# Attention scores from three pairs of four-byte parts, two heads at a time in the two halves of the array's rows, with a new order of the work and the setup inside it

## The edit

- q and k are split in two four-byte parts (float32r) instead of three bf16 parts. Three pairs of parts (high-high, high-low, low-high) of one head stand in 64 partitions: parts at rows 0, 16 and 48, the row maxima at 32 to 39, zeros in between. The even head of a pair lies in partitions 0 to 63, the odd one in 64 to 127.
- A score piece is now a pair of heads: four products over 64 rows each, in turn from the lower and upper half, each head into a bank of its own. The three score banks stay, and a pair takes two of them.
- The row maxima are turned and copied once for each half (two small products and two copies where there was one).
- GpSimd makes one low part instead of two further parts in three operations. The parts in DRAM are float32.
- Quantization no longer subtracts and adds back the weight (two of five full-width VectorE operations of each weight matrix). The preparation of the weights becomes pieces in the tables of order, with the first four parts of W_fc released before those of W_proj.
- 20 pieces `WU` are new: each is four 128-column products of the identity into bank 4, in the first step alone.
- All positions are new, and the first four and last four steps have shifts of their own for each group of work.

```diff
-Q_PART = (0, 0, 0, 1, 1, 2)
-K_PART = (0, 1, 2, 0, 1, 0)
-KR = HD * len(Q_PART)
+Q_PART = (0, 0, 1)
+K_PART = (0, 1, 0)
+PART_AT = (0, 16, 48)
+MAX_AT = 32
 MR = 8
+HR = 64
+PAIRS = H // 2
...
-    **places("S", [27.89, 28.8, 29.23, 29.32, 29.97, 30.47, 31.69, 31.75, 32.0, 33.47, 34.42, 34.8, 36.54, 37.77, 38.54, 39.92]),
-    **places("ST", [32.34, 33.36, 35.46, 36.69, 38.84, 39.67, 39.76, 41.72, 42.26, 42.34, 43.11, 43.59, 45.77, 45.9, 46.28, 46.37]),
+    **places("S", [27.91, 28.52, 31.11, 32.23, 32.95, 33.95, 37.86, 39.54]),
+    **places("ST", [35.37, 36.03, 39.1, 40.4, 41.78, 43.25, 45.18, 45.86]),
...
+        if u[0] in ("S", "ST"):
+
+            two = [SCORE_BANKS[(turns["s"] + e) % 3] for e in range(2)]
+            turns["s"] += 2
+            BANK[s, u], BEFORE[s, u] = two, [holder.get(bank) for bank in two]
...
-                    nc.gpsimd.tensor_tensor(qf[:, m], qf[:, m], qk_parts[:, 0, m], ALU.subtract).then_inc(q_step, 1)
-                    pool.wait_ge(q_step, 2 * (2 * s + i) + 1)
-                    nc.gpsimd.tensor_copy(qk_parts[:, 1, m], qf[:, m]).then_inc(q_step, 1)
-                    pool.wait_ge(q_step, 2 * (2 * s + i) + 2)
-                    nc.gpsimd.tensor_tensor(qk_parts[:, 2, m], qf[:, m], qk_parts[:, 1, m], ALU.subtract)\
+                    nc.gpsimd.tensor_tensor(qk_parts[:, 1, m], qf[:, m], qk_parts[:, 0, m].bitcast(F32), ALU.subtract)\
...
+            def setup(kind, i):
+                if kind == "WU":
...
+                    for j in range(4):
+                        mm(banks[4][:, j * P:(j + 1) * P], ident[:], ident[:])
+                    return
...
-                o = free_bank(s, ("S", h))
-                q, k = qs[s % 2], ks[s % 2]
-                for qt in range(NT):
-                    ins = mm(o[:, qt * S:(qt + 1) * S], q[0:KR, h, qt * P:(qt + 1) * P], k[0:KR, h])
-                return ins
+            def halves(s, u, left, right):
+
+                o = [None, None]
+                for t in range(NT):
+                    for e in range(2):
+                        if t == 0:
+                            o[e] = free_bank(s, u, e)
+                        rows = slice(HR * e, HR * (e + 1))
+                        ins = mm(o[e][:, t * S:(t + 1) * S], left[rows, u[1], t * P:(t + 1) * P], right[rows, u[1]])
+                return ins
...
-                    ins = mm(o[KR:KR + MR, S + qt * P:S + (qt + 1) * P], nmp[:, g % 2, qt], ident_b[:])
+                    for e in range(2):
+                        r = HR * e + MAX_AT
+                        ins = mm(o[r:r + MR, S + qt * P:S + (qt + 1) * P], nmp[:, g % 2, qt], ident_b[:])
...
-                for kt in range(NT):
-                    ins = mm(o[:, kt * S:(kt + 1) * S], k[0:KR + MR, h, kt * P:(kt + 1) * P], q[0:KR + MR, h])
-                return ins
+                return halves(s, ("ST", p), ks[s % 2], qs[s % 2])
...
-                    rows = banks[3][KR:KR + MR, S:2 * S].unsqueeze(1).to_broadcast([MR, 4, S])
-                    nc.scalar.activation(qs[b][KR:KR + MR, 4 * i:4 * i + 4], rows, ACT.Copy).then_inc(mrow_ready, 1)
+                    for e in range(2):
+                        r = HR * e + MAX_AT
+                        rows = banks[3][r:r + MR, S:2 * S].unsqueeze(1).to_broadcast([MR, 2, S])
+                        ins = nc.scalar.activation(qs[b][r:r + MR, 2 * i:2 * i + 2], rows, ACT.Copy)
+                    ins.then_inc(mrow_ready, 1)
...
-                link(nc.vector.tensor_scalar(q[:], q[:], QMAX, m, ALU.min, ALU.mult))
-                link(nc.vector.tensor_tensor(q[:], q[:], wf, ALU.subtract))
-                nc.vector.tensor_tensor(q[:], q[:], wf, ALU.add).then_inc(eff_ready, 1)
+                    nc.vector.tensor_scalar(q[:], q[:], QMAX, m, ALU.min, ALU.mult).then_inc(eff_ready, 1)
```

More of the change, by code:

```diff
@@ new lines @@
+    **places("MR", [30.55, 36.43, 39.48, 41.24]),
+    **places("ST", [35.37, 36.03, 39.1, 40.4, 41.78, 43.25, 45.18, 45.86]),
+    **places("PV", [38.41, 43.43, 45.14, 48.67]),
+    **places("TB", [43.56, 47.39, 48.92, 51.03]),
+    **places("CT", [-0.81]),
+    **places("FC", [1.83, 2.15, 3.58, 3.81]),
+    **places("PJ", [4.55, 5.33, 5.71, 5.92]),
+    **places("XT", [6.86]),
+    **places("A1", [7.83]),
+    **places("A2", [8.78]),
+    **places("ZT", [12.92]),
+    **places("QK", [15.09, 16.01]),
@@ L96 @@
-    **places("EX", [32.9, 33.18, 36.45, 36.88, 38.98, 39.31, 39.96, 41.3, 41.57, 41.76, 42.31, 42.44, 43.84, 43.97, 44.08, 44.56]),
-    **places("OV", [37.69, 41.95, 43.98, 48.01]),
+    **places("W", [-6.57]),
+    **places("CT", [-1.28]),
+    **places("GE", [1.97, 2.26, 3.17, 3.33]),
+    **places("XT", [6.66]),
+    **places("A1", [7.43]),
+    **places("LZ", [10.11]),
+    **places("ZT", [11.57]),
+    **places("ZH", [12.63]),
+    **places("QH", [15.18, 15.68]),
+    **places("GX", [20.27]),
@@ L98 @@
 }
 DVE_AT = {
[L100 to L110, removed]
@@ new lines @@
+    **places("NS", [28.89, 33.29, 35.98, 40.78]),
+    **places("NO", [44.83, 46.84, 48.79, 51.64]),
+    **places("SX", [-2.51]),
+    **places("CT", [-1.06]),
+    **places("HH", [2.18, 2.84, 3.33, 4.41]),
+    **places("X1", [6.04]),
+    **places("XT", [6.81]),
+    **places("RS", [8.44]),
+    **places("Y", [8.94]),
+    **places("BN", [9.21]),
+    **places("BA", [9.45]),
+    **places("LN", [9.76, 10.2, 10.27, 10.55]),
+    **places("NB", [10.94]),
+    **places("V", [19.0, 20.1]),
+    **places("GM", [20.22]),
@@ new lines @@
+    **places("GS", [20.84]),
+    **places("GT", [20.95]),
+    **places("BI", [23.47]),
+    **places("MA", [24.61, 25.68, 26.46, 27.05, 28.04, 28.62, 29.27, 29.7]),
+    **places("MZ", [25.1, 26.16, 27.12, 27.63, 28.41, 28.76, 29.31, 30.04]),
+    **places("SEL", [12.41, 14.13]),
+    **places("BX", [-0.32]),
+    **places("LR", [-19.52, -7.08, -6.23, -3.16, 7.72]),
+    **places("LP", [-9.19, -2.52, 1.38, 2.63]),
+    **places("QZ", [-62.42, -44.78]),
+    **places("LF", [-51.05, -35.83, -26.76, -13.48]),
@@ L125 @@
+    **places("AM", [-86.74, -81.27]),
+    **places("ZC", [-58.28]),
 }
 POOL_AT = {
[L127 to L135, removed]
+    **places("SU", [-7.61]),
+    **places("MU", [-7.12]),
+    **places("LS", [-4.29]),
+    **places("HL", [-0.15, -0.04, 5.36, 5.82]),
@@ L136 @@
+    **places("X2", [7.33]),
+    **places("ZL", [9.87]),
+    **places("QM", [12.46, 13.94]),
+    **places("AA", [44.77, 46.75, 48.23, 53.17]),
+    **places("WX", [3.47, 6.59]),
+    **places("AR", [-71.93, -56.19]),
 }
 SP_AT = {
[L138 to L142, removed]
-}
-FIRST_ONLY = ("HI", "LO", "LR", "BX", "WX", "SEL")
+    **places("X", [-13.2]),
+    **places("LG", [-6.3]),
@@ new lines @@
+    **places("WP", [21.04, 21.23]),
+    **places("RP", [22.15, 28.81]),
+    **places("OUT", [56.08]),
+}
+FIRST_ONLY = ("WU", "TF", "LA", "WF", "LB", "WT", "BT", "RT", "BC", "HF", "HP", "AM", "ZC", "QZ", "LF", "LP", "AR", "HI", "LR", "BX",
+              "WX", "SEL")
+GROUPS = {
+    "loads": ("X", "LG", "LS"),
+    "stencil": ("SU", "W", "MU", "SX", "CT"),
+    "hidden": ("FC", "GE", "HH", "HL"),
+    "project": ("PJ", "X1", "X2"),
+    "mix": ("XT", "A1", "RS", "A2", "Y"),
+    "norm": ("BN", "BA", "LN", "NB", "LZ"),
+    "turn": ("ZT", "ZH", "ZL"),
+    "heads": ("QK", "QH", "QM", "WP", "RP"),
+    "gates": ("V", "GM", "GX", "GS", "GT"),
+    "combine": ("CB", "MB", "BI"),
+    "experts": ("ME", "MA", "MZ"),
+    "scores": ("S", "MX", "MR", "NS", "CR"),
+    "shifted": ("ST", "EX"),
+    "values": ("PV", "OV", "TB"),
+    "sums": ("NO", "AA", "OUT"),
+}
@@ new lines @@
+SHIFT = {
+    "loads": {0: -0.16, 1: 7.7, 2: 4.4, 3: 0.34, 12: 10.17, 13: 1.91, 14: 10.27, 15: 10.32},
+    "stencil": {0: -6.26, 1: -0.31, 2: 0.17, 3: -1.29, 12: 0.42, 13: 1.05, 14: -1.85, 15: 0.28},
+    "hidden": {0: -1.55, 1: -0.64, 2: -1.25, 3: -2.29, 12: -0.02, 13: -0.82, 14: -1.54, 15: -1.66},
+    "project": {0: -0.58, 1: -0.9, 2: -1.14, 3: -2.06, 12: 0.23, 13: -0.87, 14: -0.63, 15: -0.5},
+    "mix": {0: -0.25, 1: -1.06, 2: -1.41, 3: -0.9, 12: -0.19, 13: 0.09, 14: 0.06, 15: -0.38},
+    "norm": {0: 0.35, 1: 0.07, 2: -1.28, 3: -0.12, 12: -0.32, 13: 0.2, 14: 1.26, 15: 0.96},
+    "turn": {0: -1.03, 1: -1.29, 2: -0.29, 3: 0.92, 12: 0.6, 13: 2.52, 14: 0.57, 15: 0.44},
+    "heads": {0: 0.59, 1: -0.73, 2: 0.28, 3: 0.41, 12: 0.39, 13: 1.93, 14: -0.06, 15: 2.89},
+    "gates": {0: -0.86, 1: -1.33, 2: -1.12, 3: -3.52, 12: -1.01, 13: -0.51, 14: -1.58, 15: 0.9},
+    "combine": {0: -1.1, 1: -1.56, 2: -0.85, 3: -1.09, 12: 0.24, 13: 0.76, 14: -0.68, 15: 0.58},
+    "experts": {0: -0.67, 1: -0.4, 2: 0.7, 3: -0.12, 12: 0.15, 13: 0.85, 14: 2.38, 15: 1.51},
+    "scores": {0: -0.54, 1: 0.03, 2: -0.03, 3: 0.1, 12: 0.07, 13: 0.14, 14: 1.16, 15: 1.24},
+    "shifted": {0: 0.4, 1: 0.2, 2: 0.25, 3: 0.2, 12: 0.1, 13: 1.1, 14: 1.41, 15: 1.53},
+    "values": {0: -0.61, 1: 0.01, 2: -0.43, 3: -0.36, 12: 0.48, 13: 0.85, 14: 0.9, 15: 1.85},
+    "sums": {0: -0.98, 1: 0.55, 2: 0.48, 3: -0.89, 12: 0.56, 13: 0.24, 14: 1.66, 15: 9.54},
```

(173 more changed lines are left out.)

438 lines of the change are left out of this document (239 added, 199 removed).

## The program it belongs to

```python
# x: (16, 256, 256)
h = lap(x)                                  # stencil with factors zX, zY, zR of the sequence
h = gelu(h @ fq(W_fc).T + 2*(h @ A_fc.T) @ B_fc.T + b_fc)        # 256 -> 1024
x = x + h @ fq(W_proj).T + 2*(h @ A_proj.T) @ B_proj.T + b_proj  # 1024 -> 256
# fq(w): scale = max|w| / 127; w + (clip(round(w/scale), -128, 127)*scale - w)
z = layernorm(x + relu(x @ W1[l] + b1[l]) @ W2[l] + b2[l]) * gamma[l] + beta[l]   # l: language of the sequence
q, k, v = split(z @ W_qkv + b_qkv)          # 16 heads of 16
att = softmax(q @ k.T / 4) @ v              # for each head, 256 x 256 scores
gate = softmax(z @ W_gate + b_gate)         # 8 experts, the two largest kept
x = x + att + sum_e combine[e] * (z @ W_experts[e] + b_experts[e])
```

## The kernel as it stood

| | before |
|---|---|
| median of 3 runs | 792.93 us |
| time of the profiled execution | 791.73 us |
| its span | 789.9 us |
| PE busy | 742.6 us (94%), 5700 instructions |
| PE weight loads busy | 593.6 us (75%) |
| VectorE busy | 584.2 us (74%) |
| ScalarE busy | 474.5 us (60%) |
| GpSimd busy | 377.2 us (48%) |
| chain that ended last | PE 85%, issue 6%, ACT 3%, DVE 2%, DMA 2% |

### Profiler output for the unedited kernel

The page is one execution under the profiler, slowest core; times in us unless marked ns, Lnnn a source line. Parts: engine busy times, 40 slices in busy tenths (PEclk is TensorE's granted clock), DMA queues, the critical chain, the costliest instruction groups (busy, mean ns, idle before and its releaser), DMA issues.

```text
span 789.9 us, 16765 instructions
## 1 busy us (share of the span) xinstructions
PE 742.6 (94%) x5700; PEld 593.6 (75%) x5700; DVE 584.2 (74%) x1562; ACT 474.5 (60%) x901; POOL 377.2 (48%) x431
## 2 busy tenths in 40 slices
PE   4963989999999999999999999999999999999895
PEld 2762969787887878797887878797878878787652
DVE  4865477877878697877777796878778786968672
ACT  1262436575757665675758566666757586666645
POOL 1326736374554546373655546363735555451301
PEclk9876899999999999999999999999999999999999
DMA  6520365427190816436270817355272807142520
GB/s 183 156 60 0 100 82 118 64 81 114 49 145 15 161 24 138 57 99 97 81 115 27 151 20 153 43 125 70 87 109 63 133 22 155 21 102 34 105 30 28
DMA packets 84427, 67.43 MB, mean 85 GB/s; under 512 B 29228, under 2 KB 77672, under 8 KB 84344
## 3 DMA queue, kind: packets, MB, share of 16 engines
q1 hardware_dynamic: 84344, 66.38, 43.7%
HBM read 49.56 MB, written 16.78 MB: 84 GB/s over the span
## 4 chain that ended last, share of the span: by engine, by line
PE 85%; issue 6%; ACT 3%; DVE 2%; DMA 2%; POOL 1%; SPq 1%; POOLq 0%; ACTq 0%; DVEq 0%
PE bank L613 79%; PE bank L715 3%; PE bank L708 2%; DMA ks<-qk_parts 1%; DMA wfc_n<-in_L_ffn_W_fc 1%; SPq L463 1%; ACT pts L912 0%; ACT wex_h L858 0%; PE bank L794 0%; ACT qs L908 0%; DVE wfc_l L985 0%; DVE wpj_l L989 0%; DVE amax L958 0%; ACT act_h L838 0%; ACT gel L846 0%
## 5 line engine op out<-in xcount | busy, mean ns | idle before, releaser
L1019 DVE TENSOR_REDUCE nm<-bank 128x2 f32<-128x512 f32 x256 | 169.7, 684 | 42.6 <-PE bank L613 42.5
L912 ACT ACTIVATE pts<-bank 128x512 f32<-128x512 f32 x256 | 140.4, 595 | 73.6 <-PE bank L613 71.2
L574 POOL TENSOR_TENSOR hid_l<-gel,hid_h 128x512 fp32r<-128x512 f32 x64 | 82.4, 1288 | 63.2 <-DVE hid_h L1068 63.2
L613 PE MATMUL bank<-wex_h,z_h 128*128 128x512 f32 x256 | 107.5, 420 | 0.0
L613 PE MATMUL bank<-wex_h,z_l 128*128 128x512 f32 x256 | 101.4, 396 | 0.0
L613 PE MATMUL bank<-wex_l,z_h 128*128 128x512 f32 x256 | 101.2, 395 | 0.0
L908 ACT ACTIVATE qs<-bank 8x1024 bf16<-8x1024 f32 x64 | 65.1, 1016 | 59.9 <-PE bank L613 59.1
L613 PE MATMUL bank<-ks,qs 96*128 96x256 bf16 x512 | 90.6, 274 | 1.3 <-ACT pts L912 1.1
L613 PE MATMUL bank<-qs,ks 104*128 104x256 bf16 x512 | 86.2, 275 | 2.1 <-ACT qs L908 1.6
L613 PE MATMUL bank<-act_h,wfc_h 128*128 128x256 f32 x256 | 76.2, 298 | 2.2 <-DVE act_l L1042 1.4
L1157 DVE SCALAR_TENSOR_TENSOR acc<-bank,cmb,acc 128x256 f32<-128x256 f32 x128 | 61.2, 478 | 22.8 <-PE bank L613 22.4
(11 more groups left out here) (175 smaller groups left out, 1915.6 us busy)
## 6 DMA issues: line engine op xcount, KB each, us to landing
qk_parts<-qk_parts_sb SPq DMA_DIRECT2D x64, 192.0 KB, 2.3
qs<-qk_parts SPq DMA_DIRECT2D x96, 128.0 KB, 4.4
ks<-qk_parts SPq DMA_DIRECT2D x96, 128.0 KB, 7.4
x<-in_x SPq DMA_DIRECT2D x16, 256.0 KB
wraw<-in_L_cond_W SPq DMA_DIRECT2D x64, 64.0 KB, 5.0
out<-acc SPq DMA_DIRECT2D x16, 256.0 KB, 2.6
up<-in_x SPq DMA_DIRECT2D x16, 128.0 KB
dn<-in_x SPq DMA_DIRECT2D x16, 128.0 KB
```

Source lines behind the costliest of these rows:

```text
L574: nc.gpsimd.tensor_tensor(hid_l[:, f], gel[:, i % 2], hid_h[:, f].bitcast(F32), ALU.subtract)\
L613: return pe.matmul(o, l, r, start=start, stop=stop)
L912: nc.scalar.activation(pts[:, (H * s + i) % PTS].rearrange("p a b -> p (a b)"), banks[BANK[s, ("ST", i)]][:], ACT.Exp).then_inc(pts_ready, 1)
L1019: nc.vector.tensor_reduce(nm[:, g % 2, :, q], banks[BANK[s, ("S", i)]][:].rearrange("p (q k) -> p q k", q=NT), AX.X, ALU.max, negate=True) ...
```

## Expected

The prediction took TensorE, busy without a gap from 120 to 740 us, to bound the kernel. From 793 us, 46 for scores and 5 for maxima were added and 30 for start and end taken off: 814 us, range 738 to 845.

## Measured

Change in run time: +6.3%.

The changed kernel takes 841.56 us (median of 4 runs, 838.99 to 845.52) against 792.73 us for the one before (4 runs beside it): the ratio is 1.063, with a 95% interval of 1.0605 to 1.0655. It is slower by 49 us. The profiled execution took 845.52 us.

What follows compares the result with a forecast made beforehand.

Steps and rivals of the forecast that it cites:

- A pair of heads alone costs 0.62 us all in: Score products on TensorE: a lone 64-row pair costs 0.09 + 0.43 + 0.10 = 0.62 us, against 0.44 before.
- The other way that the prediction allowed for: Alternating halves hide each other's weight loads: a pair costs 0.35 us, scores save 23 us, kernel about 745 us; faster 0.42.
- The scores cost 46 us more: Score products on TensorE: 256 pairs at 0.62 us instead of 0.44, 0.18 more each, add 46 us.
- The doubled turning of the maxima adds 5 us: Turning the row maxima once for each half: perhaps 5 us more.
- The start and the end give back 30 us: First 120 us: fewer quantizing operations, W_fc first and identity products give back about 28 us; shifted last steps 2.

## Review

### Why the prediction was right in direction and wrong in size

**The main cause.** The change made the kernel 49 us slower (841.56 against 792.73 us) for two reasons that add up. First, TensorE, which is busy without a gap in the middle, needs 45.78 us for a step instead of 43.77, some 28 us over 14 steps; 1.51 of those 2.01 us are the price of 64-row products between full-height ones, as the same kernel with the pairs' products run over all 128 rows ("full-height pairs" from here) has steps of 44.27 us and took 826.86 us. Second, the new order leaves more score work for the end: with one order for all steps (no shifts of the first and last four, the edge steps) and no identity products the kernel took 839.76 us and was still 18 us longer from the expert bias product (`bex`) of step 14 to the end, 15.5 of them behind the last expert product.

**A pair of heads alone costs 0.62 us all in: right.** The prediction took this from the one 64-row product of the old kernel, and assumed that a second half would hide wholly behind the first. The changed kernel shows 0.09 us on the product ahead, 0.43 for the four products and 0.11 on the one behind, 0.63 us. Running every pair twice adds only 0.23 us a pair, so the halves do stream side by side (four full-height products take 0.47 us, and four 64-row products of one half, in the old kernel cut to 64 rows, 0.54 with 0.11 from one to the next); 0.41 of the 0.63 us is going in and out. The other way that the prediction allowed for, a pair at 0.35 us since the halves hide each other's loads, is refuted by the same 0.63 us. In the Trainium skill, "TensorEngine Tiling (Array Packing)", section "Tiling Modes", it is stated that changing the tiling mode drains TensorE, while different tiles may load and multiply in parallel. By that rule a lone pair should pay at both borders and gain inside, and the trace agrees on both, with 0.09 and 0.11 us beside it and 0.22 to 0.23 us for four products. That page of the Trainium skill has in its section "Theoretical Speedup" the entry "Up to 2×" for a dimension of at most 64: true of the streaming here, and not of a lone pair.

**The scores cost 46 us more: the wrong size.** The prediction set 0.62 us against 0.44 and multiplied the difference by 256. The step grew by 2.01 us for its 16 pairs, 0.13 each and not 0.18, or 32 us over 16 steps. The 0.44 was read inside a run of score products and left out what these pay beside work of other shapes. One middle step, added up from the start of each product to the start of the next, shows it. The 64 score products took 6.80 us before, 7.21 in the changed kernel and 8.38 with pairs over all 128 rows; all the other products together took 36.97, 38.57 and 35.89 us. Measured from those 35.89, the work around a pair is 0.17 us longer in the changed kernel, which with 0.45 for the pair itself gives the 0.62 us that was forecast; but in the old kernel it was 0.07 longer already, so that two heads cost 0.49 us there and not 0.44. Over all 128 rows the changed kernel's steps take 44.27 us: 1.51 us a step less, 24 us over 16 steps, of which the medians show 15 (841.56 against 826.86 us) and the two profiled executions 22. Seven were lost in the edge steps, where a step with full-height pairs stayed as long (48.09 against 48.12 us for the second).

**The doubled turning of the maxima adds 5 us: wrong, nothing.** It was 128 products busy 17.6 us and is 256 products busy 18.2 us. Four of them start within 0.20 us (408.70 to 408.90 us) where two took 0.21 (404.00 to 404.21 us in the kernel before), so a middle step has 0.83 us of them instead of 0.82. The doubled copies fall to ScalarE, and PE has no gap in a middle step. All that PE waits for them in the edge steps and at the end is 2.3 us.

**The start and the end give back 30 us: the step that failed most.** The prediction set 28 us for the start and 2 for the shifted last steps. In fact the shifts of the first four steps and the identity products together win 3.5 us (836.3 us with them, 839.76 without, both without shifts of the last steps), and the shifts of the last four steps cost 5.3 (841.56 us with them, 836.3 without). The prediction reckoned the low clock and the idle time of the first 120 us as time that could be won. PE did run at a clock of 0.91 (0.63 before) and was busy 15.67 us instead of 6.66 between 60 and 80 us, but largely with identity products: without them the clock fell to 0.59 in that window and the kernel took 842.47 us, the same. PE waited there for ScalarE and VectorE, so a higher clock shortened little. The first expert bias product came 9 us earlier, and 7 of them were lost again by step 5: from step 0 to step 5 the changed kernel needs 231.9 us, and 224.9 with no shifts and no identity products. In that last kernel the first expert bias product starts at 102.92 us, where it stood in the old one (102.88), so the shorter quantization and W_fc ahead of W_proj brought it no earlier by themselves.

**The end had no term for the new order.** From the expert bias product of step 14 on the kernel takes 24.9 us longer (102.42 against 77.54 us), or 18.0 without shifts and identity products. The prediction had 2 us off for the shifts here and nothing for the score work that the new order leaves. Behind the last expert product the new order leaves 168 TensorE instructions where the old left 122, and that stretch takes 36.3 us instead of 22.0, with PE busy 25.96 us of it instead of 13.10. PE is idle there for 10.4 us, before for 8.9: it waits for the row maxima (`nm`, from VectorE) and the exponentials (`pts`, from ScalarE), and a pair needs two of three banks. Full-height pairs in the new order need 33.7 us and 64-row products in the old one 25.9, so the order, with the pairs' use of the banks, makes 10 to 12 us of it. How much is the order and how much the banks was not separated. The clock there was 0.97 before, 0.86 with full-height pairs, and 0.63 to 0.65 in both kernels with 64-row products; that it costs time shows where PE is the one waited for (a group of 16 value products lasts 1.07 us in the middle and 1.93 in the last 16 us; in the old kernel it lasts 1.07 there too).

**What stays open.** 0.50 us of a step remain with full-height pairs: 1.58 us more in the score products and 1.08 less in all others. Four-byte parts take 0.47 us for four products against 0.44, which by this estimate is 0.5 us a step; the further 1.1 us of the score products and the 1.08 would then be the new neighbours. No run took the two apart. The turning and the copies of the maxima hold none of it: their products take 0.83 us a step against 0.82, and PE stands idle nowhere in the step. Nor did a run take the value products and the score products of the end apart.

### What to carry to other kernels

Packing two small products side by side in the array pays for streaming and charges at the borders: here the streaming of two heads fell from 0.47 us to 0.22, for 0.41 us on entering and leaving. Estimated from these numbers, a stretch of one pair loses (0.63 us against 0.47 for the same four products at full height) and a stretch of two would just win (0.85 against 0.94), but be no more than level with two pairs of heads of the old kernel at 0.44 each. With every pair run twice, eight such products in a row took 0.66 us and 0.20 at their borders, 0.86. So such pieces should stand together, in longer stretches still, which needs banks for them; no run tried that. And read the busy time of a start or an end before counting it as a reserve: a low clock costs only where the engine is the one being waited for.

### What was new about the hardware

- Four four-byte products over 64 rows (256 columns), in turn from the lower and the upper half, take 0.43 us from the first start to that of the product behind, as two from one half do; eight take 0.66. From one half alone, bf16, two take 0.32 and four 0.54: 0.11 for each further one.
- Filling TensorE with products of no use keeps its granted clock up (1.00 against 0.75 from 40 to 60 us, 0.91 against 0.59 from 60 to 80) and moved the time by less than 1 us (841.56 against 842.47).
- At the end, where TensorE works and waits in turn, the granted clock fell to its lower level (1.2 GHz) for most of the last stretch in the changed kernel (mean 0.63) and in the old one with 64-row score products (0.65), less in the changed one with full-height pairs (0.86), and hardly in the kernel before (0.97). From 300 to 600 us, at full load, it stayed at 1.00 in all of them.
